# Down projection in three passes of split values and weights

## The edit

`W2` and `G` get high and low parts. TensorE does three fp32r products for each f32 one. In each step ScalarE makes `Gh` in three portions, and VectorE makes `Gl` from it in three portions. Once a layer, in the step of its third sequence, ScalarE makes `W2h` and GpSimd `W2l`; GpSimd first waits for VectorE's second scaling of probabilities. The low parts lie where the raw values were. The scratch for software DMA descriptors goes from 8192 to 2048.

```diff
                 if o == 0:
                     take("A1", v_out, b.n_d + 1)
-                    pe.wait_ge(w_2, 32 * (b.d.layer + 1))
-                    pe.wait_ge(v_hid, 4 * (b.n_d + 1))
+                    pe.wait_ge(g_w2l, b.d.layer + 1)
+                    pe.wait_ge(v_gl, 3 * (b.n_d + 1))
+                to, cols = A[1][:, o * SEQ:(o + 1) * SEQ], slice(o * P, (o + 1) * P)
                 for m in range(MT):
-                    last = mm(A[1][:, o * SEQ:(o + 1) * SEQ], W2[:, m, o * P:(o + 1) * P], G[:, m, :],
-                              start=(m == 0), stop=(m == MT - 1))
+                    mm(to, W2h[:, m, cols], Gh[:, m, :], start=(m == 0), stop=False)
+                    mm(to, W2h[:, m, cols], Gl[:, m, :], start=False, stop=False)
+                    last = mm(to, W2l[:, m, cols], Gh[:, m, :], start=False, stop=(m == MT - 1))
...
+            def cut_w2(b):                                              # ScalarE
+                act.wait_ge(w_2, 32 * (b.q.layer + 1))
+                f(W2h[:, 0:MT - 1, :], W2[:, 0:MT - 1, :], ACT.Copy)
+                f(W2h[0:MLAST, MT - 1, :], W2[0:MLAST, MT - 1, :], ACT.Copy).then_inc(a_w2h, 1)
+
+            def cut_hidden(b, slot):                                    # ScalarE
+                act.wait_ge(v_hid, 4 * b.n_f + slot - 1)
+                for rows, tiles in parts(slot):
+                    last = f(Gh[rows, tiles, :], G[rows, tiles, :], ACT.Copy)
+                last.then_inc(a_gh, 1)
...
                 if b.a:
                     evac_p(b, 0)
+                if third:
+                    cut_w2(b)
+                if b.a:
                     exps(b, 1)
...
                     evac_chunk(b, 6)
+                if ffn:
+                    cut_hidden(b, 3)
+                if b.q:
                     evac_chunk(b, 7)
                 if b.a:
                     evac_p(b, 2)
+                if ffn:
+                    cut_hidden(b, 4)
...
                     evac_chunk(b, 8)
                     evac_chunk(b, 9)
+                if ffn:
+                    cut_hidden(b, 5)
                 if b.a:
                     evac_p(b, 3)
...
+            def hidden_low(b, slot):                                    # VectorE
+                dve.wait_ge(a_gh, 3 * b.n_f + slot - 2)
+                for rows, tiles in parts(slot):
+                    last = v.tensor_tensor(Gl[rows, tiles, :], G[rows, tiles, :], Gh[rows, tiles, :].bitcast(f32),
+                                           ALU.subtract)
+                last.then_inc(v_gl, 1)
...
                 if b.a:
                     maxima(b, 3)
+                if ffn:
+                    hidden_low(b, 3)
                 if b.q:
                     rotate(b, 5)
                 if ffn:
                     hidden(b, 5)
                 if b.a:
                     scale_p(b, 3)
+                if ffn:
+                    hidden_low(b, 4)
                 if b.a:
                     evac_o(b, 2)
                 if b.q:
                     rotate(b, 6)
                     rotate(b, 7)
                     norms(b, 1)
+                if ffn:
+                    hidden_low(b, 5)
                 if b.a:
                     evac_o(b, 3)
                     add_attention(b)
...
+            def cut_w2(b):                                              # GpSimd
+                pool.wait_ge(a_w2h, b.q.layer + 1)
+                x, y = slice(0, MT - 1), slice(0, MLAST)
+                p.tensor_tensor(W2l[:, x, :], W2[:, x, :], W2h[:, x, :].bitcast(f32), ALU.subtract)
+                p.tensor_tensor(W2l[y, MT - 1, :], W2[y, MT - 1, :], W2h[y, MT - 1, :].bitcast(f32),
+                                ALU.subtract).then_inc(g_w2l, 1)
...
                     for slot in range(3):
                         add_turned(b, slot)
+                if b.q is not None and b.q.kind == "L" and isinstance(b.q.seq, int) and b.q.seq == 2:
+                    pool.wait_ge(v_p, part(b, 1, 2))
+                    cut_w2(b)
...
-    nc = bacc.Bacc("TRN2", target_bir_lowering=False, num_devices=1, dynamic_dma_scratch_size=8192)
+    nc = bacc.Bacc("TRN2", target_bir_lowering=False, num_devices=1, dynamic_dma_scratch_size=2048)
```

More of the change, by code:

```diff
@@ L141, in tower_kernel @@
         W1h = sb("W1h", [P, KD, W1N], f32r)
-        W2 = sb("W2", [P, MT, DIM])
+        with ExitStack() as raw_weights:
+            W2 = raw_weights.enter_context(nc.sbuf_tensor("W2", [P, MT, DIM], f32))
+        W2l = sb("W2l", [P, MT, DIM], f32r)
+        W2h = sb("W2h", [P, MT, DIM], f32r)
         with ExitStack() as before_stack:
@@ L147, in tower_kernel @@
         W1l = sb("W1l", [P, KD, W1N], f32r)
-        G = sb("G", [P, MT, SEQ])
+        with ExitStack() as raw_hidden:
+            G = raw_hidden.enter_context(nc.sbuf_tensor("G", [P, MT, SEQ], f32))
+        Gl = sb("Gl", [P, MT, SEQ], f32r)
+        Gh = sb("Gh", [P, MT, SEQ], f32r)
         tab = sb("tab", [P, TT, 4, DH])
@@ L244, in tower_kernel @@
         a_woh, a_ot, g_wol = sem("a_woh"), sem("a_ot"), sem("g_wol")
-        a_wh, a_w1h = sem("a_wh"), sem("a_w1h")
+        a_wh, a_w1h, a_w2h, a_gh = sem("a_wh"), sem("a_w1h"), sem("a_w2h"), sem("a_gh")
         v_bias = sem("v_bias")
@@ L255, in tower_kernel @@
         v_aff = sem("v_aff")
-        g_wl, g_w1l = sem("g_wl"), sem("g_w1l")
+        g_wl, g_w1l, g_w2l = sem("g_wl"), sem("g_w1l"), sem("g_w2l")
+        v_gl = sem("v_gl")
         g_root, g_rn = sem("g_root"), sem("g_rn")
@@ L281, in queries, with parts @@
             return (a_qT, b.n_a + 1) if u == 0 else (v_qT, (UNITS - 1) * b.n_a + u)
+        def parts(slot):
+            m = 2 * (slot - 3)
+            if m + 1 < MT - 1:
+                return [(slice(0, P), slice(m, m + 2))]
+            return [(slice(0, P), slice(m, m + 1)), (slice(0, MLAST), slice(m + 1, m + 2))]
         def bodies(eng, body):
@@ L1030, in local_step @@
                 second = b.q is not None and b.q.kind == "L" and isinstance(b.q.seq, int) and b.q.seq == 1
+                third = b.q is not None and b.q.kind == "L" and isinstance(b.q.seq, int) and b.q.seq == 2
                 if b.a is None and start:
@@ L1565, in _ @@
             dve.wait_ge(v_emb, 4 * SEQS)
-            v.memset(W2[:, MT - 1, :], 0.0).then_inc(tail_zeroed, 1)
+            v.memset(W2h[:, MT - 1, :].bitcast(f32), 0.0)
+            v.memset(W2l[:, MT - 1, :].bitcast(f32), 0.0).then_inc(tail_zeroed, 1)
             v.memset(qz[:, :, :, :], 0.0).then_inc(qz_zeroed, 1)
@@ L1640, in cut_w1 @@
                 if isinstance(b.q.layer, int) and b.q.layer == 0:
-                    p.memset(G[:, MT - 1, :], 0.0).then_inc(tail_zeroed, 1)
+                    p.memset(Gh[:, MT - 1, :].bitcast(f32), 0.0)
+                    p.memset(Gl[:, MT - 1, :].bitcast(f32), 0.0).then_inc(tail_zeroed, 1)
+            def cut_w2(b):
[4 more added lines that the diff above has]
+                                ALU.subtract).then_inc(g_w2l, 1)
             def body(b):
```

## The program it belongs to

```python
def ffn_layer(x, g, bln, W1, b1, W2, b2):
    ...                                       # layer norm: xn
    hg = xn @ W1 + b1
    a, gate = jnp.split(hg, 2, -1)
    return a * jax.nn.gelu(gate, approximate=False) @ W2 + b2
for i in range(DEPTH):                        # 6
    x = attn_layer(shift_tokens(x), Wqkv[i], q_scale[i], k_scale[i], Wo[i]) + x
    x = ffn_layer(shift_tokens(x), ln_g[i], ln_b[i], W1[i], b1[i], W2[i], b2[i]) + x
```

## Where the time went without the edit

| | before |
|---|---|
| time, median of 3 | 3364.34 us (3364.24 to 3364.39) |
| profiled execution, time / span | 3368.2 us / 3366.4 us |
| TensorE busy | 3179.6 us, 94% |
| VectorE busy | 2749.1 us, 82% |
| ScalarE busy | 2306.5 us, 69% |
| GpSimd busy | 1823.5 us, 54% |
| granted TensorE clock, mean | 0.992 |
| chain that ended last | PE 61%, DVE 16%, ACT 11%, issue 10% |

### Profiler output for the unedited kernel

The page is one execution under the profiler, slowest core; times in us unless marked ns, Lnnn a source line. Parts: engine busy times, 40 slices in busy tenths (PEclk is TensorE's granted clock), DMA queues, the critical chain, the costliest instruction groups (busy, mean ns, idle before and its releaser), DMA issues.

```text
span 3366.4 us, 86707 instructions
## 1 busy us (share of the span) xinstructions
PE 3179.6 (94%) x28608; PEld 2753.8 (82%) x28608; DVE 2749.1 (82%) x8032; ACT 2306.5 (69%) x6773; POOL 1823.5 (54%) x1101
## 2 busy tenths in 40 slices
PE   3899998899999999999999999999999999999997
PEld 2777777788888888888888888888888888888886
DVE  6787878888888888888888888888888888888874
ACT  2566667767677767677676767676776768676763
POOL 5311124755567565666555675656665556755550
PEclk9999999999999999999999999999999999999998
DMA  4000011000010000100000110001000001100001
GB/s 116 4 5 6 4 35 48 1 1 0 7 37 31 10 0 0 43 14 27 1 0 13 31 33 8 0 0 43 14 27 1 0 7 37 35 6 0 0 0 51
DMA packets 45098, 58.79 MB, mean 17 GB/s; under 512 B 15632, under 2 KB 32012, under 8 KB 44696
## 3 DMA queue, kind: packets, MB, share of 16 engines
q1 hardware_dynamic: 43288, 51.11, 4.9%
q0 software_dynamic: 1536, 4.20, 0.5%
HBM read 51.10 MB, written 4.19 MB: 16 GB/s over the span
## 4 chain that ended last, share of the span: by engine, by line
PE 61%; DVE 16%; ACT 11%; issue 10%; ACTq 0%; DMA 0%; DVEq 0%; POOL 0%; POOLq 0%; SPq 0%
PE A L657 7%; PE A L478 7%; PE A L480 6%; PE A L479 6%; PE T L498 4%; PE O L570 3%; PE S L525 3%; PE T L550 3%; DVE t L1288 3%; ACT Pr L927 3%; PE S L593 3%; PE S L595 3%; PE S L596 3%; DVE Pr L1266 2%; DVE qr L1284 2%
## 5 line engine op out<-in xcount | busy, mean ns | idle before, releaser
L1595 POOL TENSOR_TENSOR qr<-qr,t 128x512 f32<-128x512 f32 x448 | 604.0, 1349 | 960.5 <-DVE t L1288 960.5
L927 ACT ACTIVATE Pr<-Pr,nm 128x128 f32<-128x128 f32 x1536 | 594.5, 388 | 253.1 <-DVE nm L1227 252.6
L478 PE MATMUL A<-Wh,xsh 128*128 128x512 f32 x1344 | 581.0, 432 | 11.0 <-DVE xT L1388 9.9
L479 PE MATMUL A<-Wl,xsh 128*128 128x512 f32 x1344 | 534.7, 398 | 0.0
L480 PE MATMUL A<-Wh,xsl 128*128 128x512 f32 x1344 | 534.4, 398 | 0.0
L1604 POOL TENSOR_TENSOR rn<-ssq,minus_half 128x32 f32<-128x32 f32 x96 | 520.7, 5424 | 0.0
L1616 POOL TENSOR_TENSOR qr<-qr,rn 128x512 f32<-128x512 f32 x384 | 446.5, 1192 | 7.5
L1266 DVE TENSOR_TENSOR Pr<-Pr,rr 128x512 f32<-128x512 f32 x448 | 434.8, 1010 | 7.7
L1227 DVE CUSTOM_DVE_ANT_0 Pr<-S,mk 128x128 f32<-128x128 f32 x1792 | 402.3, 283 | 22.2 <-issue 21.9
L1288 DVE TENSOR_TENSOR t<-raw,tab 128x512 f32<-128x512 f32 x448 | 404.8, 903 | 0.0
L1284 DVE TENSOR_TENSOR qr<-raw,tab 128x512 f32<-128x512 f32 x448 | 367.4, 820 | 9.4 <-ACT raw L860 9.3
(11 more groups left out here) (160 smaller groups left out, 8593.2 us busy)
## 6 DMA issues: line engine op xcount, KB each, us to landing
Wraw<-in_l_wqkv SPq DMA_DIRECT2D x72, 256.0 KB, 3.0
W1raw<-in_l_w SPq DMA_DIRECT2D x6, 1408.0 KB, 6.0
Wo<-in_l_wo SPq DMA_DIRECT2D x6, 1024.0 KB, 5.6
W<-in_l_w SPq DMA_DIRECT2D x6, 640.0 KB
kept<-hT SPq DMA_DIRECT2D x8, 256.0 KB, 2.5
qr<-kept SPq DMA_DIRECT2D x1, 2048.0 KB, 7.8
tab<-in_tab_l SPq DMA_DIRECT2D x6, 256.0 KB, 3.3
Wraw<-in_wq SPq DMA_DIRECT2D x4, 256.0 KB, 5.8
```

The lines of the kernel that those rows point to most:

```text
L478: mm(ps[:, :], xsh[:, k, toks], Wh[:, k, kind, cols], start=(k == 0 and b.q.kind == "L"), stop=False)
L479: mm(ps[:, :], xsh[:, k, toks], Wl[:, k, kind, cols], start=False, stop=False)
L927: last = f(x, x, ACT.Exp, bias=nm[:, u % 2, i:i + 1], scale=-1.0, accum_out=rs[:, u % 2, i:i + 1])
L1595: p.tensor_tensor(chunk(slot), chunk(slot), t2[:, slot % 2, :], ALU.add).then_inc(g_add, 1)
```

## On the chip

New time over old: 1.0148, so slower.

The changed kernel takes 3415.11 us (median of four runs, 3413.77 to 3416.73) where the kernel before took 3364.36 us in the same comparison: 1.0148 times as long, 95% interval 1.0136 to 1.016. That is 50.8 us slower; the profiled spans, 3413.0 and 3366.4 us, differ by 46.6 us.

What follows compares the result with a forecast made beforehand. The prediction took TensorE, busy 94% of the span, to bound the steps where the change acts. It summed 3364 - 40 (saving) + 20 (given back) + 3 (W2 split and scratch) to about 3347 us, 8 in 10 between 3315 and 3395.

Steps and rivals of the forecast that it cites:

- TensorE's saving: Down projection: eighteen fp32r products replace twelve f32 records, saving 0.32 to 0.52 us a half, 31 to 50 us in all.
- The size of the subtractions: VectorE, late in the step: two whole and two half-width subtractions, about 2.2 us a step, 106 us in all.
- Gives back about half of the saving, some 20 us: Output projection: low parts for third and fourth unit move back up to 1.4 and 2.2 us, costing some 20 us.
- The split of W2 as a few us: The split of W2, six times, and the smaller scratch together should cost a few us, 3 in the sum.
- ScalarE's copies as free: ScalarE's copies come to some 2 us a step, mostly in its waits for TensorE; no term in the sum.
- The way to a slower kernel, near 3395 us: VectorE has no room ahead of low parts; TensorE waits about 1.5 us more a step, 72 us; slower: chance 0.32.

## Looking back

### Why the prediction was wrong

The prediction was 3347 us, within 3315 to 3395 us, with faster as the likelier side; the kernel took 3415.11 us against 3364.36 us.

**The main cause is where VectorE's subtractions for the low part of the hidden values stand.** They stand among VectorE's last work of a step, ahead of the low part of the attention output that the output projection needs, and ahead of work that GpSimd waits for; and the last of them begins just behind a GpSimd addition that holds it. TensorE's waits at the output projection for VectorE grew from 5.3 to 40.9 us. With all three moved behind the last low part of the attention output, every instruction kept, the kernel took 3349.43 us: 65.7 us less than the changed kernel, and 0.9947 times the kernel before. The place is dear even for next to no work: with the subtractions cut to a column but left there, the kernel took 3366.62 us, with none at all 3340.31 us.

**TensorE's saving: right for the ordinary steps.** It was put at 31 to 50 us over 48 steps, from the first-to-last times of fp32r products in the up projection. With the subtractions out of the way an ordinary step takes 55.56 us instead of 56.35 us; 0.79 us over 48 steps would be 38 us. No run shows so much for the whole kernel: with no subtraction at all it took 3340.31 us, 24 us less than before.

**The size of the subtractions: mis-sized.** They were priced at 2.2 us a step, by another subtraction of the same form that takes 693 ns. They take 3.55 us a step where the change put them (170.3 us over 48 steps), and 2.23 us (107.0 us) when moved. The price was that of the instruction alone; what was missing is the engine beside it. The instruction of 256 columns on 128 partitions takes 1480 ns in the changed kernel and 418 ns when moved.

**"Gives back about half of the saving, some 20 us": the step that failed.** The prediction let the later low parts of the attention output take back that much, alike in every step. For an ordinary step it nearly held: of 0.79 us it gave back 0.54 us, 26 us over 48 such steps. But the price was taken from the steady step and spread over all of them. In the first, third and eighth step of a layer VectorE and GpSimd have weights and tables to split and scale as well. In a third step VectorE's scaling of probabilities took 4.12 us under GpSimd's subtractions for W1 instead of 3.12 us, TensorE waited 3.05 us for what stands behind it instead of 1.60 us, and its granted clock then stood at half for 6.8 us; in three of the five first steps TensorE waited some 2 us longer at the turn of the loop over layers. Those 16 steps became 50.7 us longer than before (23.5, 19.1 and 8.1 us), while the 24 ordinary ones became 5.7 us shorter. With the last portion alone moved the kernel took 3383.76 us, so 31.4 us go with the place of the one portion that meets GpSimd's addition in nearly every step, and a further 34.3 us with that of the other two.

**The split of W2 as a few us: right.** Without GpSimd's part of it the kernel took 3409.95 us, 5.2 us less. The third step of a layer, where it stands, is long mostly for VectorE's subtractions: with those moved it falls from 62.88 to 58.52 us in one layer, W2's split kept, against 58.20 us before. The start of the kernel, up to the end of the first residual addition, grew by some 2 us, which is all that the smaller scratch can have cost.

**ScalarE's copies as free: right.** Without them as well as the subtractions but for a column the kernel took 3366.01 us, against 3366.62 us with them.

**The way to a slower kernel, near 3395 us,** was that VectorE has no room ahead of the low parts and TensorE waits 1.5 us more in each step. It named the right engine and the right wait, but again as one wait for every step.

What the runs don't separate: the 14 us between 3340.31 us, with no subtraction at all, and the 3326 us that the saving alone would give. In the trace without subtractions the saving is missing in the first steps of a layer (0.07 to 0.64 us longer than before) and in four of the six third steps, and the start of the kernel is 2.1 us longer. 5 us of it may be GpSimd's part of the W2 split; the rest was not tried.

### What to carry to other kernels

Work added to an engine that is not the bottleneck is priced by what stands behind it in that engine's order, not by its length: look for the place where that engine waits anyway, and put it behind the last result that others wait for. Price it in each kind of step, and first in those that carry extra work, for a steady step shows the most room. An instruction on VectorE that reads two operands in SBUF is also priced by what GpSimd runs at that moment, and a one-column stand-in is not free there: leave it out altogether if its cost is the question.

### What the runs showed of the hardware

**GpSimd's additions hold VectorE's two-operand instructions in SBUF.** A subtraction of one column on 42 partitions took 1.25 us when it began 0.05 us behind a GpSimd addition of 1.28 us, and 256 columns took 1.52 us in that place and 0.42 us elsewhere. VectorE's subtraction with one operand in PSUM, the low part of the attention output, took 0.67 to 0.69 us in the changed kernel, whatever GpSimd did. The Trainium skill, "SBUF — State Buffer", section "SBUF: two separate sides", has this as a lock: a VectorE instruction with two SBUF inputs and a GpSimd instruction that reads SBUF take the shared pair of ports in turn, for the whole instruction. For GpSimd's additions and subtractions the traces agree: in an eighth step a 512-column subtraction on VectorE, begun under GpSimd's subtraction for Wqkv, took 1.39 us, where most take 0.68 us. For its power instruction they don't: under one of 5.42 us on 128 x 32 the four subtractions of a step took 1.95 us together, as if alone. By that rule they would have waited for its end; the measurement decides.

**The turn of the loop over layers has a wait of its own.** At its three turns the first transposes of TensorE waited 4.6 us in all before, put down to "issue". In the changed kernel it was 11.7 us, put down to GpSimd, though the semaphore's count had been reached some 20 us earlier. The wait is long in every run whose last subtraction stands ahead of the last low part of the attention output (11.1 us without GpSimd's part of the W2 split, 10.4 and 11.3 us with the subtractions cut to a column), and short in the others (5.0 us with the last and 5.4 us with all moved, 4.9 us with none), with as many TensorE instructions. So some 7 us of the 50.8 us lie there, and go with the same place. The traces also show what comes just ahead of its end: at all 24 turns of the eight traces the transposes begin 1.6 to 1.9 us after a transfer of 16 KB on the instruction queue (q8 on the page) has landed. Where the wait is short, that transfer starts 0.8 to 1.3 us before TensorE's last product ends; where it is long, 0.6 to 1.4 us after. So it looks like a wait for instructions; no run tested that, and why the transfer starts later isn't shown.

**TensorE's clock fell behind its longer waits, and that is part of the loss.** Between 700 and 3290 us the granted clock of the changed kernel was at half, 1.2 of 2.4 GHz, for 44 us in ten stretches, each behind a wait of TensorE of 1.8 to 4.1 us, among them the three longer turns of the loop; before it was so for 14 us in four, behind waits of 1.8 and 2.1 us, and with no subtraction at all never. What a stretch of 3.4 us costs is seen in the kernel before: the second step of a layer took 58.41 us at full clock and 59.85 us with one such stretch, behind the same wait of 1.77 us. At that price of 1.4 us the 30 us more at half cost some 13 us of the 46.6 us between the two profiles, by estimate; the runs don't separate it from the waits ahead of it.
